# Unit one-hots three ahead, three banks for unit products, a split chunk product, and a third buffer for the tile one-hots

**Profiler page.** How to read it: one execution, slowest core, us unless ns; L and a number is a source line. 1 busy time by engine, 2 the same in 40 slices (tenths; PEclk the granted TensorE clock), 3 DMA queues, 4 the chain that set the end, 5 groups by cost and what they waited for, 6 DMA issues and landing times.

```text
span 6261.8 us, 148642 instructions
## 1 busy us (share of the span) xinstructions
PE 5152.5 (82%) x47405; PEld 3855.7 (62%) x47405; DVE 4266.2 (68%) x14186; ACT 3085.3 (49%) x7697; POOL 4037.5 (64%) x4177
## 2 busy tenths in 40 slices
PE   3399899989898989998989898997888888888545
PEld 2266666666666666666666666666777777777522
DVE  7687877777888777777788777776444444444322
ACT  1145545544554454445455445454666666666312
POOL 4777777776776666767676666677555555555610
PEclk7699999999999999999999999999999999999755
DMA  4222222222222222122222122211344444343310
GB/s 93 67 67 56 53 53 51 52 54 53 49 53 48 53 48 53 43 52 54 53 49 53 48 53 48 54 42 47 104 113 108 105 111 106 105 113 104 74 36 21
DMA packets 694369, 406.90 MB, mean 65 GB/s; under 512 B 550752, under 2 KB 563623, under 8 KB 693239
## 3 DMA queue, kind: packets, MB, share of 16 engines
q1 hardware_dynamic: 560489, 259.84, 17.7%
q0 software_dynamic: 133184, 138.25, 8.3%
HBM read 287.14 MB, written 110.61 MB: 64 GB/s over the span
## 4 chain that ended last, share of the span: by engine, by line
PE 60%; DVE 21%; issue 12%; DVEq 3%; ACT 2%; POOL 1%; SPq 1%; DMA 1%; POOLq 0%
PE PS L1352 22%; PE PS L1366 17%; PE PS L1397 8%; DVE wlo L1070 6%; PE PS L1389 5%; DVE Hs L1129 3%; DVE S L1105 2%; PE PS L1284 2%; DVE Xr L852 2%; PE PS L1282 2%; ACT VT L655 2%; DVE PS L846 1%; DVEq L758 1%; POOL sorted_d L570 1%; DVE VT L1137 1%
## 5 line engine op out<-in xcount | busy, mean ns | idle before, releaser
L570 POOL DMA_INDIRECT sorted_d<-S,sidx x3125 | 3043.4, 974 | 1285.7 <-issue 995.1
L1352 PE MATMUL PS<-khot,wlo 128*128 128x343 bf16 x12528 | 2078.2, 313 | 207.8 <-DVE wlo L1070 182.5
L655 ACT COPY VT<-PS 128x343 f32<-128x343 f32 x4176 | 1891.6, 475 | 690.4 <-PE PS L1352 679.4
L1352 PEld LDWEIGHTS PS<-khot,wlo 128*128 128x128 bf16 x12528 | 1098.9, 98 | 1113.9 <-ACT VT L655 429.7
L1366 PE MATMUL PS<-VT,Hs 128*64 128x126 f32 x22736 | 1312.9, 278 | 177.1 <-issue 124.0
L579 POOL DMA_INDIRECT S<-h_tab,gsrc_i x1037 | 989.4, 954 | 660.4 <-DMA gew<-in_edge_weight 361.1
L1366 PEld LDWEIGHTS PS<-VT,Hs 128*64 128x64 f32 x22736 | 1269.9, 141 | 228.9 <-issue 141.2
L1069 DVE TENSOR_SCALAR khot<-iota_k,acol 128x686 bf16<-128x686 f16 x2088 | 888.9, 426 | 682.5 <-PE PS L1352 675.9
L1070 DVE SCALAR_TENSOR_TENSOR wlo<-iota_b,acol,PS 128x384 bf16<-128x384 bf16 x2088 | 1258.5, 603 | 0.0
L1397 PE MATMUL PS<-Hs,S 128*65 128x128 f32 x7808 | 915.6, 274 | 101.2 <-DVE Hs L1129 98.7
L1397 PEld LDWEIGHTS PS<-Hs,S 128*65 128x65 f32 x7808 | 844.8, 138 | 168.2 <-issue 168.2
(11 more groups left out here) (271 smaller groups left out, 2509.6 us busy)
## 6 DMA issues: line engine op xcount, KB each, us to landing
S<-sorted_d SPq DMA_DIRECT2D x492, 260.0 KB
S<-in_edge_attr SPq DMA_DIRECT2D x125, 800.0 KB
sorted_d<-S,sidx POOLq DMA_INDIRECT x3125
S<-h_tab,gsrc_i POOLq DMA_INDIRECT x1037
h_tab<-Hs SPq DMA_DIRECT2D x7, 448.0 KB, 3.8
Hs<-rec_d SPq DMA_DIRECT2D x2, 1568.0 KB, 10.3
out<-VT SPq DMA_DIRECT2D x6, 448.0 KB, 3.5
src_c<-in_src SPq DMA_DIRECT2D x125, 12.5 KB
```

Of the source, the lines that this page charges most:

```text
L570: pool.indirect_dma_start(out=sorted_d, out_offset=bass.IndirectOffsetOnAxis(ap=sidx[:, q, t:t + 1], axis=0), in_=es[:, q, t, :], in_offse ...
L655: nc.scalar.copy(A_out[:, h * (B // 2):(h + 1) * (B // 2), k * SPAN:(k + 1) * SPAN], A_ps[(2 * k + h) % 3].rearrange("p (h d) -> p h d", d ...
L1352: last = mm(A_ps[(2 * k + h) % 3], wlo[:, k % 2, n, :], khot[:, k % 2, h * KH:(h + 1) * KH], start=(n == 0), stop=(n == 2))
```

**Timings so far.**

| what | value |
|---|---|
| time, median of 3 (lowest to highest) | 6269.41 us (6263.70 to 6279.68) |
| time of the profiled execution, and its span | 6263.65 us, 6261.8 us |
| TensorE, VectorE, ScalarE, GpSimd busy | 82%, 68%, 49%, 64% of the span |
| first batch-row products of two batches that follow each other | at 4262.68 and 4295.13 us |
| windows of the unit loop | first at 4391.92, last of the loop at 5870.96 us |
| weighting of one chunk by ScalarE | 4.15 us |
| end of one window to the first gather behind its index load | 5311.07 to 5314.83 us |
| granted TensorE clock, 300 to 4200 us and 4400 to 5600 us | 0.97 and 0.93 |

**Task.**

```python
h = jnp.maximum(_layernorm(x), 0.0)
h = jnp.dot(h, W) + b
x = x + segment_sum(edge_weight[:, None] * h[src], dst, N)      # layer 0
h = jnp.maximum(_layernorm(x), 0.0)
sums = segment_sum(edge_attr, src, N)                           # layer 1
v_e = sums / jnp.maximum(segment_sum(ones, src, N), 1.0)[:, None]
out = jnp.concatenate([h, v_e, global_attr[0] for every node], axis=1)
for Wi, bi, gi, bti in layers:                                  # three of them
    out = _batchnorm(jax.nn.relu(out @ Wi + bi), gi, bti)
x = x + out
```

**Modification.**

- Unit one-hots are made three units ahead of the unit that VectorE adds (before: one ahead on both engines), and their rows have nine load buffers instead of six.
- Results of unit products go round three PSUM banks instead of two.
- VectorE adds a window's result and makes the next window's one-hot after the second unit behind that window (`j == 1` and `j == PPC + 1`), not right before the next nine units.
- The window product writes even tiles to partitions 0 to 63 and odd tiles to 64 to 127 of its bank; `AT` holds both halves, and they are added later, by a product with `fold` where a transpose stood.
- `khot` and `wlo` of the tile batches have three buffers instead of two.
- Left out below: the three index tables that now share one tensor, and the assertions.

```diff
@@ -47,12 +47,14 @@
 NL = 27
-LR = 6
+LR = 9
 PPC = 9
...
 ON_ACT = (1, 4, 6, 9, 11, 14, 16)
-MADE = [sum((j in ON_ACT) == (n in ON_ACT) for j in range(1, n + 1)) for n in range(2 * PPC + 1)]
+LEAD = 3
+BY_ACT = [n % (2 * PPC) in ON_ACT for n in range(2 * PPC + LEAD)]
+MADE = [BY_ACT[0:n + 1].count(BY_ACT[n]) for n in range(2 * PPC + LEAD)]
 
...
@@ -213,8 +216,8 @@
         nprel = sb("nprel", [P, 2, UT])
-        khot = sb("khot", [P, 2, KEY], bf16)
-        wlo = sb("wlo", [P, 2, 3, P], bf16)
+        khot = sb("khot", [P, 3, KEY], bf16)
+        wlo = sb("wlo", [P, 3, 3, P], bf16)
         iota_k = sb("iota_k", [P, KEY], f16)
@@ -277,8 +280,8 @@
         dup_ps = bank(7, NP)
-        win_ps = [bank(n, P, D) for n in (0, 1)]
-        pair_ps = [bank(n, P, W) for n in (2, 3)]
+        win_ps = [bank(n, P) for n in (0, 1)]
+        pair_ps = [bank(n, P, W) for n in (2, 3, 5)]
         f_ps = bank(7, P, D)
...
@@ -703,15 +706,17 @@
             act.wait_ge(s_pt, 1)
+            for j in range(LEAD):
+                if BY_ACT[j]:
+                    pair(j, j, 1)
             weigh(0, 0, 1)
...
                 for j in range(2 * PPC):
-                    if j + 1 in ON_ACT:
-                        pair(2 * PPC * i + j + 1, j + 1, 2 * PPC // LR * i + (j + 1) // LR + 1)
+                    if BY_ACT[j + LEAD]:
+                        pair(2 * PPC * i + j + LEAD, j + LEAD, 2 * PPC // LR * i + (j + LEAD) // LR + 1)
                     if j == PPC - 1:
...
                 weigh(2 * i + 2, 0, i + 2)
-            pair(2 * PPC * NL + 1, 1, 2 * PPC // LR * NL + 1)
             for c in range(2 * NL + 1, CA):
...
@@ -1065,9 +1070,10 @@
                     t = j * TA + k
-                    dve.wait_ge(s_ap, 2 * (TA * b + k) + 2)
-                    V.tensor_scalar(khot[:, k % 2, :], iota_k[:, :], acol[:, t:t + 1], None, ALU.is_equal)
-                    V.scalar_tensor_tensor(out=wlo[:, k % 2, :, :], in0=iota_b[:, :].unsqueeze(1).broadcast_to([P, 3, P]),
+                    if before is not None or k:
+                        dve.wait_ge(s_ap, 2 * (TA * b + k))
+                    V.tensor_scalar(khot[:, k % 3, :], iota_k[:, :], acol[:, t:t + 1], None, ALU.is_equal)
+                    V.scalar_tensor_tensor(out=wlo[:, k % 3, :, :], in0=iota_b[:, :].unsqueeze(1).broadcast_to([P, 3, P]),
                                            scalar=acol[:, TB + t:TB + t + 1], in1=aT_ps[:, 2:5, t:t + 1].broadcast_to([P, 3, P]),
@@ -1109,14 +1115,14 @@
                 dve.wait_ge(s_wp, c + 3)
-                a = AT[0:D, ds(to, P)]
+                a = AT[:, ds(to, P)]
                 V.tensor_tensor(a, a, win_ps[0], ALU.add)
...
                 dve.wait_ge(s_wp, c + 3)
-                a = AT[0:D, ds(to, P)]
+                a = AT[:, ds(to, P)]
                 V.tensor_tensor(a, a, win_ps[1], ALU.add)
@@ -1134,24 +1140,27 @@
                 dve.wait_ge(s_pp, p + 1)
                 a = VT[0:W, ds(to, P)]
-                V.tensor_tensor(a, a, pair_ps[j % 2], ALU.add)
+                V.tensor_tensor(a, a, pair_ps[j % 3], ALU.add)
                 V.drain().then_inc(s_pa, 1)
 
...
                 dve.wait_ge(s_sc[q], 16 * T * (NI + 2))
             chunk(0, 0, 1)
-            pair(0, 0, 1)
+            for j in range(LEAD):
+                if not BY_ACT[j]:
+                    pair(j, j, 1)
             with dve.Fori(0, NL) as i:
                 p0 = 2 * PPC * i
                 for j in range(2 * PPC):
-                    if j + 1 not in ON_ACT:
-                        pair(p0 + j + 1, j + 1, 2 * PPC // LR * i + (j + 1) // LR + 1)
+                    if not BY_ACT[j + LEAD]:
+                        pair(p0 + j + LEAD, j + LEAD, 2 * PPC // LR * i + (j + LEAD) // LR + 1)
                     add_pair(p0 + j, j)
-                    if j == PPC - 1:
+                    if j == 1:
                         add_chunk(2 * i)
                         chunk(2 * i + 1, 1, i + 1)
-                add_chunk_odd(2 * i + 1)
-                chunk(2 * i + 2, 0, i + 2)
+                    if j == PPC + 1:
+                        add_chunk_odd(2 * i + 1)
+                        chunk(2 * i + 2, 0, i + 2)
             add_pair(NP - LR, 0)
             add_pair(NP - LR + 1, 1)
@@ -1349,7 +1358,7 @@
                         for n in range(3):
-                            last = mm(A_ps[(2 * k + h) % 3], wlo[:, k % 2, n, :], khot[:, k % 2, h * KH:(h + 1) * KH],
+                            last = mm(A_ps[(2 * k + h) % 3], wlo[:, k % 3, n, :], khot[:, k % 3, h * KH:(h + 1) * KH],
                                       start=(n == 0), stop=(n == 2))
@@ -1386,15 +1395,16 @@
                 for t in range(TG):
-                    last = mm(win_ps[q], gat[:, q, t * D:(t + 1) * D], S_oh[:, t * P:(t + 1) * P],
-                              start=(t == 0), stop=(t == TG - 1))
+                    half = slice(t % 2 * D, t % 2 * D + D)
+                    last = mm(win_ps[q][half, :], gat[:, q, t * D:(t + 1) * D], S_oh[:, t * P:(t + 1) * P],
+                              start=(t < 2), stop=(t >= TG - 2))
                 last.then_inc(s_wp, 1)
...
             def pair(p, j, made):
-                pe.wait_ge(s_oha if j in ON_ACT else s_oh, made)
-                pe.wait_ge(s_pa, p + 4)
+                pe.wait_ge(s_oha if BY_ACT[j] else s_oh, made)
+                pe.wait_ge(s_pa, p + 3)
                 for t in range(UT):
-                    last = mm(pair_ps[j % 2], ld[:, j % LR, t, :], poh[:, j % PR, t * P:(t + 1) * P],
+                    last = mm(pair_ps[j % 3], ld[:, j % LR, t, :], poh[:, j % PR, t * P:(t + 1) * P],
                               start=(t == 0), stop=(t == UT - 1))
@@ -1402,11 +1412,11 @@
                 for j in range(2 * PPC):
-                    pair(2 * PPC * i + j + 1, j + 1, (len(ON_ACT) * i if j + 1 in ON_ACT else (2 * PPC - len(ON_ACT)) * i + 1) + MADE[j + 1])
+                    pair(2 * PPC * i + j + 1, j + 1, BY_ACT[0:2 * PPC].count(BY_ACT[j + 1]) * i + MADE[j + 1])
                     if j == PPC - 1:
...
                 window(2 * i + 2, 0)
-            pair(2 * PPC * NL + 1, 1, len(ON_ACT) * NL + 1)
+            pair(2 * PPC * NL + 1, 1, BY_ACT[0:2 * PPC].count(BY_ACT[1]) * NL + MADE[1])
             for c in range(2 * NL + 1, CA):
@@ -1422,8 +1432,8 @@
                 for b in range(GB):
-                    last = nc.tensor.transpose(V_all[:, b * D:(b + 1) * D], AT[0:D, (i * GB + b) * P:(i * GB + b + 1) * P],
-                                               ident[0:D, 0:D])
+                    last = mm(V_all[:, b * D:(b + 1) * D], AT[:, (i * GB + b) * P:(i * GB + b + 1) * P], fold[:, 0:D],
+                              start=True, stop=True)
                 last.then_inc(s_at2, 1)
```

More of the change, by code:

```diff
@@ L67 @@
 assert HU * HV >= B and HT % ST == 0
-assert CS * T == TT and TT * P == E and EG + NB * TA * P == E and RA <= P and NB == BI * NI + 1 and TB <= P
+assert CS * T == TT and TT * P == E and EG + NB * TA * P == E and RA <= P and NB == BI * NI + 1 and TB <= P and TA % 3 == 0
 assert UB * (NI + 2) == CS and UB == BI and NP - LR + 2 >= NU + B - 1 and 2 * NL + 6 < CA
-assert 2 * PPC % LR == 0 and 2 * PPC % PR == 0 and 2 * PPC not in ON_ACT and CA % 2 == 1
+assert 2 * PPC % LR == 0 and 2 * PPC % PR == 0 and not BY_ACT[0] and CA % 2 == 1
 def gnn_kernel(nc, x, src, dst, ea, ew, w0, b0, gattr, w1, b1, w2, b2, w3, b3, g1, bt1, g2, bt2, g3, bt3, out):
@@ L184, in gnn_kernel @@
         bases2 = sb("bases2", [P, NP])
-        beta_i = sb("beta_i", [1, NP], i32)
-        tau_i = sb("tau_i", [1, NP], i32)
+        tables = sb("tables", [P, NP], i32)
+        beta_i = tables[0:1, :]
+        tau_i = tables[32:33, :]
+        bases_i = tables[64:65, 0:2 * RB]
         mm_i = sb("mm_i", [P, 2], i32)
@@ L196, in gnn_kernel @@
         bases = sb("bases", [P, 2 * RB])
-        bases_i = sb("bases_i", [1, 2 * RB], i32)
         outs = sb("outs", [P, 1])
@@ L469, in _ @@
                     sp.wait_ge(s_bso, 32)
-                    sp.dma_start(bases_i[:, :], basei_d.rearrange("(o c) f -> o (c f)", o=1)).then_inc(s_bl, 16)
+                    sp.dma_start(bases_i, basei_d.rearrange("(o c) f -> o (c f)", o=1)).then_inc(s_bl, 16)
                     with nc.allow_non_contiguous_dma(reason="one row for all partitions"):
@@ L1005, in _ @@
             V.tensor_scalar(bases2[:, :], beta_ps, float(P), 1.0, ALU.mult, ALU.add)
-            V.tensor_scalar(beta_i[:, :], beta_ps[0:1, :], float(P), None, ALU.mult)
-            V.tensor_tensor(iotap_f[0:1, :], iotap_f[0:1, :], dup_ps[0:1, :], ALU.subtract)
+            V.tensor_scalar(beta_i, beta_ps[0:1, :], float(P), None, ALU.mult)
+            V.tensor_tensor(iotap_f[32:33, :], iotap_f[32:33, :], dup_ps[32:33, :], ALU.subtract)
             fence()
-            V.tensor_scalar(tau_i[:, :], iotap_f[0:1, :], float(NU - 1), float(P), ALU.min, ALU.mult)
+            V.tensor_scalar(tau_i, iotap_f[32:33, :], float(NU - 1), float(P), ALU.min, ALU.mult)
```

(2 more changed lines are left out.)

**After the run.** Run time went down by 6.8%.

The changed kernel took 5841.95 us (median of 8 runs, 5837.73 to 5844.01) against 6268.37 us, a ratio of 0.932 with a 95% interval of 0.931 to 0.933: 426 us less, where 329 less had been forecast, and below the stated range of 5870 to 6060. The profiled execution has a span of 5836.9 us, 424.9 less than before.

What follows compares the result with a forecast made beforehand. GpSimd, issuing indirect transfers one at a time, was taken as the floor of both the tile batches and the unit loop. 6269 - 270 (loop) - 60 (batches) = about 5940 us, range 5870 to 6060.

Steps and rivals of the forecast that it cites:

- The unit loop: Stage of units and chunks: of the gathers' 349 us of waiting beyond issue, about 270 us come back.
- The bound of the tile batches: Tile batches: GpSimd's scatter has little slack, 23 x 3.91 = 90 us at most; 60 us expected.
- The wait of the tile products: Tile batches: TensorE waits 207.8 us at the tile products, mostly for VectorE; a third buffer removes most of it.
- Three unit one-hots in hand: Unit loop: with earlier chunk one-hots and a third bank, removes 3.30 us and much of 0.58 per pair of units.
- The split: Chunk product in the unit loop: alternating column halves makes its 34 matmuls take 2.0 us, 3.3 less than 5.27.
- The early place for the chunk's one-hot: Unit loop: building chunk one-hots earlier helps take away TensorE's 3.30 us wait ahead of the chunk product.
- The third bank: Unit products: with earlier chunk one-hots and three unit one-hots, removes 3.30 us and much of 0.58 per pair.
- The way to slower: Unit loop: VectorE blocks at the chunk sum, gather to index load run in series, 6500 us; slower given 0.03.

**Why the prediction was right in direction and too small in size.**

The main cause of the 426 us is the third buffer of the tile one-hots. With it alone the kernel took 6041.47 us for 6266.82, 225 us less, and in its trace, as in that of the whole change, GpSimd's scatter all but stops waiting (2 to 3 us beyond issue, 291 before) and ends 245 to 247 us earlier. The unit loop gave 208 us, and the last stretch took 30 back.

- **The bound of the tile batches was the step that failed.** The prediction saw that a third buffer removes TensorE's wait for VectorE, and that GpSimd's scatter is the floor. Both hold. But it read the scatter's slack from one wait of 3.91 us, counted it once in five batches, made "at most 90 us" of it and expected 60. In the trace of the kernel before, the scatter waits for VectorE's ranks 81 times, 289.7 us in all; from the 36th of its 125 chunks on it waits in three of every five, and the wait in the sample was the shortest of its three (5.03, 4.53 and 3.91 us). The page's row for the scatter held the sum: 1285.7 us idle, of which 995.1 were issue. With the third buffer VectorE waits 313 us less for a free one-hot buffer, the ranks are there in time, and 1.2 us of the 289.7 are left. Since the scatter's busy and issue time rose by 43 us, 245 us came out, four times the term.
- **The wait of the tile products was undercounted as well.** Their idle time was 207.8 us and fell by 163, but their busy time fell by 154 more with the same count and nearly the same mean. Products that start one tile at a time are each counted to the end of the last of them, and they ran in 1161 unbroken pieces before and 461 after.
- **The unit loop was over-sized: 270 expected, 208 came.** The prediction put TensorE's 20 us a chunk below GpSimd's 21.3, and left 79 of the gathers' 349 us of waiting without naming a wait for them. In fact 141 were left, and a chunk took 24.0 us (1296.3 / 54). TensorE's work is 20.0 of that (an estimated 1.4 of it lost at half clock), and 4.0 are waits, 153.0 us at the chunk products and 62.3 at the unit products over 54 chunks. The larger part comes from ScalarE's program order: the weighting of a chunk's rows stands behind a unit one-hot that waits for a free buffer. With the weighting moved ahead of that one-hot the kernel took 5713.74 us, 128 less, the waits at the chunk products fell to 23.4 us, the loop ran at 21.4 us a chunk, and GpSimd was the floor that the prediction had named.
- **The parts of the loop were weighed wrongly.** Three unit one-hots in hand carry the most: with one in hand, and the chunk's one-hot at its old place, the kernel took 5993.57 us against 5829.68 with three in hand and the old place. The split, put at 3.3 us a chunk, is worth 1.7 in the loop: with the product in one piece the kernel took 5912.31 us, 70 more than the change, its loop 94 more. The 3.3 came from 5.27 us at a granted clock of 0.73; at 1.00 the product took 3.90 us in one piece and 2.15 split. The early place for the chunk's one-hot, meant to take 3.3 us of waiting out of every chunk, gives nothing (5829.68 us without it, 5841.95 with it). The third bank, counted as a help, costs 28 us (5814.13 us with two): it lets TensorE run ahead into a single wait of 4.1 us, and the chunk product behind that wait ran at a granted clock of 0.50 and took 4.07 us instead of 2.15. With two banks the half clock falls on unit products instead, but there is less of it and less waiting: the loop's granted clock was 0.95 for 0.93.
- **A cost was not counted.** Adding the two halves by a product with the folding matrix takes 41.4 us where the transposes took 11.4, on the path of the last stretch, which grew by 30.5 us; with the product in one piece and the transposes back it took 259.0 us, as before.
- **The way to slower did not come.** It was a series of gather, weighting, product and index load, 31.3 us a chunk and 6500 us in all. VectorE does meet the chunk's sum two units after the product, but the four did not fall into series; the gathers' waiting beyond issue fell from 349 us to 141.

The errors partly cancelled: the batches gave 185 us more than forecast, the loop 62 less and the end 30 less, so the miss of 97 us looks smaller than the error in its largest term.

The Trainium skill, "TensorE: Matmul & The Clock Gate", Part 3, says that matmuls at different tile positions of the array run at the same time. The trace agrees: 34 matmuls that alternate between two column halves took 2.15 us at a granted clock of 1.00, against 3.90 us at the same clock in one half, in the run with the product in one piece. The Trainium skill, "TensorE: Matmul & The Clock Gate", Part 1, says that the idle state of the clock is 1.2 GHz and the busy one 2.4 GHz. The trace shows both, 0.50 behind 4.10 us of idleness and 1.00 behind 1.61 us.

**What to carry to other kernels.**

Take the slack of an engine from its row over the whole stage, idle less issue, and not from one sample of a periodic stage: one wait, counted once in five batches, gave 90 us here where the row said 291. A duration holds at the clock at which it was read, so look at the granted clock beside it before one price is set against another. Where a stage has several engines near the same load, the largest load is only a floor: follow the program order of each in-order engine to the wait in front of the product, and ask whether work that stands there (here a weighting behind a one-hot) could have gone first. And a buffer that lets TensorE run ahead to one long wait can cost more than it brings: here a third PSUM bank cost 28 us, and the loop's granted clock was 0.93 with it and 0.95 without.

**What the runs showed of the hardware.**

The cost of a wait for TensorE is not in its idle column alone. After 4.10 us of idleness the same 34 matmuls took 4.07 us at a granted clock of 0.50, and 2.15 us at 1.00 after 1.61 us. The length of the wait alone does not say which level follows: with the chunk's one-hot at its old place one such product ran at 1.00 after 3.90 us of idleness, in 2.18 us, and another at 0.50 after 3.63 us, in 4.10 us.

The 34 float32 matmuls took 3.90 us in one column half and 2.15 us alternating between the two, both at a granted clock of 1.00. And a transpose of a float32 block was one instruction where a product with a constant matrix was two: 98 against 196 instructions, 11.4 against 41.4 us. GpSimd starts one indirect transfer every 1.25 us (0.94 busy and 0.30 issue in the gathers); that was the pace of the tile batches in the changed kernel (1.26 us a scatter), and of the unit loop once the weighting was moved (17 gathers, 21.3 us, in a chunk of 21.4).
